# Last stage of a decoder kernel: probabilities transposed by a product with a diagonal of reciprocal row sums, in a new order of the engines

### Which function is being tuned?

```python
x = x + _L0_attn_ref(_layernorm(x), ...)          # before the stage of the change
x = x + _L0_xattn_ref(_layernorm(x), ctx_2048, ctx_2048)
x = x + _L0_ffn_ref(_layernorm(x), L0_ffn_w1, L0_ffn_w2)

def _L0_xattn_ref(q, k, v):                        # d = 512, h = 8 heads
    qh = q.reshape(b * h, d // h, m)
    kh = k.reshape(b * h, d // h, -1)
    vh = v.reshape(b * h, c // h, -1)
    qk = jnp.einsum('bdm,bdn->bmn', qh, kh) * scale
    sm = jax.nn.softmax(qk, axis=-1)
    ret = jnp.einsum('bmn,bcn->bcm', sm, vh)
    return ret.reshape(b, c, m)

# _L0_ffn_ref
h = bitlinear(x, w1)      # rows of x rounded to 255 levels, w1 to -1, 0, 1
h = new_gelu(h)           # 0.5 * h * (1 + tanh(c * (h + 0.044715 * h**3)))
return bitlinear(h, w2)
```

### What was edited?

The row sums' reciprocals no longer scale the 512 columns of a unit. GpSimd scales the identity by them (128 columns, into the new tile over, with four buffers), and PE multiplies the unscaled probabilities by that diagonal, which transposes and scales them at once. The waits between the engines keep their names. The order of the work within a period is rewritten for PE, ACT, GpSimd and DVE: the last probabilities of a tile and blocks 1 to 3 of its first product move to the next period, and pairs of units that stood together are spread between other work. In the diff below, the removed lines of the order of ACT and DVE, and unchanged lines, are left out.

```diff
@@ -1388,6 +1388,7 @@
+            over = tb("over", [P, 4, P])
...
@@ -1479,7 +1480,8 @@
-                        last = pe.transpose(pT[:, k * P:(k + 1) * P], Pb[:, u % 4, k * P:(k + 1) * P], ident)
+                        last = pe.matmul(pT[:, k * P:(k + 1) * P], Pb[:, u % 4, k * P:(k + 1) * P], over[:, u % 4, :],
+                                         start=True, stop=True)
...
@@ -1541,35 +1543,46 @@
-                    cur, nxt, b, c, d = tile(p, 0), tile(p, -1), tile(p, 1), tile(p, 2), tile(p, 3)
-                    for j in range(HC):
-                        t, v = (cur, j + 1) if j + 1 < HC else (nxt, 0)
-                        if t is not None:
-                            scores(t, v)
-                        if j == 0 and b is not None:
-                            values(b)
-                        if j == 1 and d is not None:
-                            product2(d, 1)
-                        if j == 3 and b is not None:
-                            product1(b, 0)
-                            product1(b, 1)
-                        if cur is not None:
-                            probabilities(cur, 2 * j)
-                        if j == 0 and d is not None:
-                            product2(d, 0)
-                        if j == 2 and cur is not None:
-                            ctx_by_key(cur)
-                        if j == 3 and c is not None:
-                            hq_by_channel(c, 0)
-                        if j == 3 and b is not None:
-                            product1(b, 2)
-                            product1(b, 3)
-                        if cur is not None:
-                            probabilities(cur, 2 * j + 1)
-                        if j == 2 and b is not None:
-                            xq_by_channel(b)
-                        if j == 3 and c is not None:
-                            hq_by_channel(c, 1)
+                    nxt, cur, b, c, d = tile(p, -1), tile(p, 0), tile(p, 1), tile(p, 2), tile(p, 3)
+                    if c is not None:
+                        product1(c, 1)
+                    if d is not None:
+                        hq_by_channel(d, 0)
+                    if c is not None:
+                        product1(c, 2)
+                    if b is not None:
+                        probabilities(b, 7)
+                    if c is not None:
+                        product1(c, 3)
+                    if cur is not None:
+                        scores(cur, 1)
+                    if b is not None:
+                        values(b)
+                    if d is not None:
+                        hq_by_channel(d, 1)
+                        product2(d, 0)
+                    if cur is not None:
+                        probabilities(cur, 0)
+                        scores(cur, 2)
+                        probabilities(cur, 1)
+                        probabilities(cur, 2)
+                        scores(cur, 3)
+                    if d is not None:
+                        product2(d, 1)
+                    if cur is not None:
+                        probabilities(cur, 3)
+                        ctx_by_key(cur)
+                        probabilities(cur, 4)
+                    if b is not None:
+                        xq_by_channel(b)
+                    if cur is not None:
+                        probabilities(cur, 5)
+                    if nxt is not None:
+                        scores(nxt, 0)
+                    if b is not None:
+                        product1(b, 0)
+                    if cur is not None:
+                        probabilities(cur, 6)
...
@@ -1626,41 +1639,54 @@
...
+                    nxt, cur, b, c, d = tile(p, -1), tile(p, 0), tile(p, 1), tile(p, 2), tile(p, 3)
+                    if c is not None:
+                        tanhs(c, 0)
+                    if b is not None:
+                        probabilities(b, 7)
+                    if d is not None:
+                        hq_by_channel(d, 0)
+                    if c is not None:
+                        squares(c, 2)
+                    if cur is not None:
+                        exps(cur, 2)
+                        exps(cur, 3)
+                    if c is not None:
+                        tanhs(c, 1)
+                        squares(c, 3)
+                    if d is not None:
+                        hq_by_channel(d, 1)
+                    if cur is not None:
+                        probabilities(cur, 0)
+                    if c is not None:
+                        tanhs(c, 2)
+                    if cur is not None:
+                        probabilities(cur, 1)
+                        exps(cur, 4)
+                        exps(cur, 5)
+                    if c is not None:
+                        tanhs(c, 3)
+                    if cur is not None:
+                        probabilities(cur, 2)
+                        exps(cur, 6)
+                        probabilities(cur, 3)
+                        ctx_by_key(cur)
+                        exps(cur, 7)
+                        probabilities(cur, 4)
+                    if nxt is not None:
+                        context(nxt)
+                    if b is not None:
+                        xq_by_channel(b)
+                    if cur is not None:
+                        probabilities(cur, 5)
+                        probabilities(cur, 6)
+                    if nxt is not None:
+                        exps(nxt, 0)
+                    if b is not None:
+                        squares(b, 0)
+                        squares(b, 1)
+                    if nxt is not None:
+                        exps(nxt, 1)
...
@@ -1676,8 +1702,8 @@
-                    pool.tensor_tensor(Pb[:, u % 4, :], Pb[:, u % 4, :], rsum[:, u:u + 1].to_broadcast([P, 512]),
-                                       ALU.mult).then_inc(sem("Pn"), 1)
+                    pool.tensor_tensor(over[:, u % 4, :], con[:, C_ID * P:(C_ID + 1) * P],
+                                       rsum[:, u:u + 1].to_broadcast([P, P]), ALU.mult).then_inc(sem("Pn"), 1)
...
@@ -1685,17 +1711,24 @@
-                    cur, nxt, b, d = tile(p, 0), tile(p, -1), tile(p, 1), tile(p, 3)
-                    for j in range(HC):
-                        if cur is not None:
-                            normalise(cur, 2 * j)
-                            normalise(cur, 2 * j + 1)
-                        if j == 1 and b is not None:
-                            rstd(b, ve2, rstd2, "2")
-                        if j == 1 and nxt is not None:
-                            rstd(nxt, ve1, rstd1, "1")
-                        if j == 1 and d is not None:
-                            result(d)
+                    nxt, cur, b, d = tile(p, -1), tile(p, 0), tile(p, 1), tile(p, 3)
+                    if cur is not None:
+                        normalise(cur, 0)
+                    if nxt is not None:
+                        rstd(nxt, ve1, rstd1, "1")
+                    if cur is not None:
+                        normalise(cur, 1)
+                    if b is not None:
+                        rstd(b, ve2, rstd2, "2")
+                    if cur is not None:
+                        normalise(cur, 2)
+                        normalise(cur, 3)
+                        normalise(cur, 4)
+                        normalise(cur, 5)
+                        normalise(cur, 6)
+                        normalise(cur, 7)
+                    if d is not None:
+                        result(d)
...
@@ -1805,51 +1838,78 @@
...
+                    nxt, cur, b, c, d = tile(p, -1), tile(p, 0), tile(p, 1), tile(p, 2), tile(p, 3)
+                    if nxt is not None:
+                        statistics(nxt, st1, mv1, ve1, "1", 64.0)
+                    if c is not None:
+                        hidden(c, 1)
+                        cube(c, 0)
+                    if cur is not None:
+                        sum_inverse(cur, 0)
+                    if c is not None:
+                        hidden(c, 2)
+                        cube(c, 1)
+                    if cur is not None:
+                        sum_inverse(cur, 1)
+                    if c is not None:
+                        hidden(c, 3)
+                    if cur is not None:
+                        maximum(cur, 2)
+                        maximum(cur, 3)
+                    if c is not None:
+                        gelu(c, 0)
+                        cube(c, 2)
+                    if cur is not None:
+                        sum_inverse(cur, 2)
+                    if b is not None:
+                        attended(b)
+                    if c is not None:
+                        gelu(c, 1)
+                        gelu_max(c, 0)
+                    if b is not None:
+                        statistics(b, st2, mv2, ve2, "2", 1.0)
+                    if cur is not None:
+                        sum_inverse(cur, 3)
+                        maximum(cur, 4)
```

(39 more changed lines are left out.)

### What does the profiler show before the change?

How to read it: one execution, slowest core, us unless ns; L and a number is a source line. 1 busy time by engine, 2 the same in 40 slices (tenths; PEclk the granted TensorE clock), 3 DMA queues, 4 the chain that set the end, 5 groups by cost and what they waited for, 6 DMA issues and landing times. The chain is left out here.

```text
span 3683.6 us, 63704 instructions
## 1 busy us (share of the span) xinstructions
PE 3429.0 (93%) x19816; PEld 2046.2 (56%) x19846; DVE 2236.5 (61%) x3984; ACT 1744.3 (47%) x4467; POOL 1755.0 (48%) x3100
## 2 busy tenths in 40 slices
PE   5899999999999999999999999999999999677776
PEld 4465566555556565656665666565655566233333
DVE  3555555665555555556556666555655555488887
ACT  2344444444444444444444444444444444365554
POOL 0455555555555555545555555555555554233332
PEclk9999999999999999999999999999999999788887
DMA  3211111112111111112111111121111110400000
GB/s 125 81 52 52 52 52 52 52 42 78 47 52 52 52 52 52 52 61 70 44 46 47 52 52 52 63 75 52 52 52 53 52 52 17 155 16 9 9 9 15
DMA packets 112328, 193.49 MB, mean 53 GB/s; under 512 B 54384, under 2 KB 54512, under 8 KB 101872
## 3 DMA queue, kind: packets, MB, share of 16 engines
q1 hardware_dynamic: 111984, 189.21, 15.2%
HBM read 172.39 MB, written 16.79 MB: 51 GB/s over the span
## 5 line engine op out<-in xcount | busy, mean ns | idle before, releaser
L502 PE MATMUL A<-xt,wqkv_sb 128*128 128x512 f32 x2048 | 993.8, 629 | 10.7 <-DMA cw<-in_convw 9.0
L1014 DVE SCALAR_TENSOR_TENSOR cv<-A,cw,cv 128x511 f32<-128x511 f32 (+2 forms) x768 | 574.0, 747 | 444.4 <-ACT cv L790 426.2
L502 PEld LDWEIGHTS A<-xt,wqkv_sb 128*128 128x128 f32 x2048 | 404.1, 203 | 443.9 <-issue 435.1
L1252 POOL TENSOR_TENSOR gle<-con,cur 128x512 f32<-128x512 f32 x128 | 135.1, 1077 | 1030.0 <-PE A L513 1030.0
L577 PE MATMUL A<-wout_sb,yT 128*128 128x512 f32 x1024 | 463.8, 596 | 11.1 <-ACT yT L858 11.1
L553 PE MATMUL A<-wz_sb,xt 128*128 128x512 f32 x1024 | 458.6, 596 | 14.3 <-DVE cv L1014 7.8
L1279 POOL TENSOR_TENSOR Xs<-Xs,Xd 128x126 f32<-128x126 f32 (+22 forms) x992 | 391.9, 395 | 77.7
L1276 POOL TENSOR_TENSOR Xd<-As,Xs 128x126 f32<-128x126 f32 (+22 forms) x992 | 383.3, 386 | 78.9 <-DVE As L1070 8.2
L804 ACT ACTIVATE th<-cv 128x512 f32<-128x512 f32 x256 | 161.7, 632 | 433.6 <-DVE cv L1014 433.6
L790 ACT ACTIVATE cv<-A,cw 128x512 f32<-128x512 f32 x256 | 175.5, 685 | 366.0 <-PE A L502 348.1
L553 PEld LDWEIGHTS A<-wz_sb,xt 128*128 128x128 f32 x1024 | 191.6, 191 | 250.2 <-issue 250.2
(11 more groups left out here) (183 smaller groups left out, 6416.3 us busy)
## 6 DMA issues: line engine op xcount, KB each, us to landing
wqkv_sb<-in_wqkv SPq DMA_DIRECT2D x64, 1024.0 KB, 6.5
wz_sb<-in_wz SPq DMA_DIRECT2D x32, 1024.0 KB, 7.3
wout_sb<-in_wout SPq DMA_DIRECT2D x32, 1024.0 KB, 6.1
wn<-in_wffn SPq DMA_DIRECT2D x32, 320.0 KB, 3.3
a_x<-in_x SPq DMA_DIRECT2D x4, 1024.0 KB, 5.4
xT_scratch<-xts SPq DMA_DIRECT2D x4, 1024.0 KB, 3.9
xt<-xT_scratch SPq DMA_DIRECT2D x4, 1024.0 KB, 4.9
b_xacc<-in_x SPq DMA_DIRECT2D x4, 1024.0 KB, 5.4
```

Source lines behind the costliest of these rows:

```text
L502: last = pe.matmul(slot(kind, m)[:, :], wqkv_sb[:, k, n * P:(n + 1) * P], xt[:, k, :], start=(k == 0), stop=(k == HC - 1))
L1014: ins = dve.scalar_tensor_tensor(o, slot(kind, m)[:, 0:T - j], cw[:, par, n, TAPS - 1 - j:TAPS - j], o, ALU.mult, ALU.add)
L1252: pool.tensor_tensor(gle[:, c % 2, :, :], le, per_head(cur[:, par, GLOG, c, :]), ALU.mult)\
```

### How long did it take before?

| what | before |
|---|---|
| time, median of 3 runs | 3684.01 us (3678.67 to 3690.62) |
| profiled execution | 3685.38 us, span 3683.6 us |
| PE busy over the span | 3429.0 us (93%) |
| DVE busy | 2236.5 us (61%) |
| ACT busy | 1744.3 us (47%) |
| POOL busy | 1755.0 us (48%) |
| busy share of PE in the last six slices of 92 us, in tenths | 6 7 7 7 7 6 |
| busy share of DVE in them | 4 8 8 8 8 7 |
| clock granted to TensorE in them | 7 8 8 8 8 7 |

### What did the forecast say?

Neither engine was taken as full: the order in which DVE and PE meet sets the period. From 30.7 to 28.3 us a tile, sixteen tiles save 38 us and a later end gives 4 back: 3650 us, between 3622 and 3684.

### Did it help?

Change in run time: -1.5%.

| | before | after |
|---|---|---|
| median | 3687.03 us (4 runs, 3678.67 to 3690.62) | 3632.47 us (4 runs, 3627.06 to 3636.5) |
| ratio | | 0.9854, 95% interval 0.9831 to 0.9877 |
| span of the profiled execution | 3683.6 us | 3632.5 us |

What follows compares the result with a forecast made beforehand.

Steps and rivals of the forecast that it cites:

- The order in which the engines meet sets the period, and spreading DVE's steps shortens it: Last stage: neither DVE (86 of 100 us busy) nor PE (77) is full; the order in which they meet sets the period.
- The period would be 28.3 us: Last stage: a tile goes from 30.7 to 28.3 us, with DVE working 26.4 us and PE near 26.
- PE's added work, 4.4 us a tile: PE's transposes: a group of four goes from 0.60 to about 1.15 us, or 4.4 us more PE work a tile.
- The low clock costs some 2 us of PE work a tile: Last stage: of PE's 23.7 us of work a tile, some 2 us come from the low clock behind its idle time.
- Sixteen tiles save 38 us, and a later end gives back 4: Last stage: sixteen tiles at 28.3 us save 38 us, and a later end of the last tile gives 4 back.
- The way to the other side, 32 us a tile with a lasting wait and low clock: Last stage: PE still waits about 5 us a tile, low clock, second passes on top: 32 us, kernel 3705 us; slower 0.15.

### Why was the prediction right in the outcome, and which of its sizes were off?

The main cause of the 54 us is the new order of the work: with it alone, the kernel took 0.9925 of its time, 28 us less. Before, PE waited 4.39 us a tile for a reciprocal that stood behind 6.9 us of other steps of DVE; the new order spreads these steps. The other 26 us come from the product with the diagonal on top of that order, and half to two thirds of them because GpSimd's passes get narrow and no longer stretch the steps of DVE. In terms of DVE, which is the busiest engine of the stage before, it worked 26.37 us and idled 4.36 of the 30.73 us of a tile before; after, it works 24.57 and idles 2.82 of 27.39 us. These two differences are the 3.34 us of a tile, and over 14 tiles 46 us were saved.

| kernel | time, ratio to before | one tile | DVE works | DVE idle | PE works | clock |
|---|---|---|---|---|---|---|
| before | 3684 us | 30.73 us | 26.37 | 4.36 | 23.40 | 0.83 |
| the change | 3632 us, 0.9854 | 27.39 us | 24.57 | 2.82 | 24.73 | 1.00 |
| new order alone | 3655 us, 0.9925 | 28.89 us | 27.46 | 1.43 | 23.23 | 0.94 |
| diagonal alone | 3713 us, 1.0095 | 32.36 us | 25.21 | 7.15 | 27.01 | 0.91 |
| before, PE's gaps filled with 46 idle transposes | 3666 us, 0.9951 | 29.29 us | 26.08 | 3.21 | 26.35 | 1.00 |
| the change, with GpSimd's wide pass put back | 3645 us, 0.9892 | 28.33 us | 26.78 | 1.55 | 25.05 | 1.00 |
| the change, transposes in one pass, unscaled | 3625 us, 0.9846 | 27.04 us | 24.68 | 2.36 | 21.37 | 1.00 |

Point by point:

- **The order in which the engines meet sets the period, and spreading DVE's steps shortens it.** Right. Before, 6.9 us of other DVE work stood between the maxima of one pair of units and the reciprocals of it, and PE waited 4.39 us a tile for that. With the new order alone, DVE's idle time fell from 4.36 to 1.43 us a tile, and a tile took 28.89 us, although GpSimd's wide passes then stretched DVE's work to 27.46 us.
- **The period would be 28.3 us.** It was 27.39. The sum had DVE's 26.4 us of work and left 1.9 us for waits, without a row for the waits. The term that failed is DVE's work, taken as unchanged: it fell to 24.57 us. About 1.1 us of that is shorter steps, as GpSimd no longer passes over the 128x512 probabilities beside them (the queries' step alone went from 1.24 to 0.54 us), and the rest is steps that follow one another without a pause, whose records overlap. DVE's idle time was 2.82 us and not 1.9, so two errors in part cancelled. From the new order alone to the whole change, DVE's work fell by 2.89 us and its idle time rose by 1.39. With a wide pass put back into the changed kernel, DVE's work rose by 2.21 us and the kernel took 12 to 14 us more.
- **PE's added work, 4.4 us a tile.** PE makes two passes for each product with the diagonal, where a transpose was one. Somewhat high: a group of four went from 0.60 to 1.05 us, or 3.6 us a tile, and PE's busy time in the changed kernel, with the second pass and without it, differs by 3.36 us a tile. That it hides beside DVE was right for the new order: taking the second pass away again shortened a tile by 0.35 us only. In the old order it does not hide. There the diagonal made the kernel slower by 0.95%: PE worked 3.61 us a tile more, still waited 3.10 us for the lump on DVE, and the two groups behind that wait took up to 2.08 us at low clock.
- **The low clock costs some 2 us of PE work a tile.** Right as a size: PE's same work took 23.40 us at a clock of 0.83, and 21.37 us at 1.00 in the changed kernel with one-pass transposes. The clock did rise to 1.00 with the change. What it was worth on the path was left unsaid. With the gaps of PE filled by 46 transposes of no use a tile and everything else as before, the clock was 1.00, a tile took 29.29 us and the kernel 18 us less; the changed kernel is 1.90 us a tile below that, so the clock is not the main cause. This overlaps with the order, whose shorter waits raise the clock too, so it is not a term to be added to the others.
- **Sixteen tiles save 38 us, and a later end gives back 4.** 14 full periods saved 46 us, the end gave back 1.3, and 9.4 us came from the filling of the pipeline up to the second tile's values, which the sum did not have apart. This start is mainly the order's: it took 56.5 us before, 48.4 us with the new order alone and 58.1 us with the diagonal alone. The clock rose there too, from 0.69 to 0.92, but it explains little of this: two kernels in the old order with filled gaps needed 57.6 and 53.8 us for the start at 0.85 and 0.87, and the new order alone 48.4 us at 0.81. No row stood behind the 4 us that a later end was to give back.
- **The way to the other side, 32 us a tile with a lasting wait and low clock.** That is what the diagonal does without the order: 32.36 us a tile, with a wait of 3.10 us and a clock of 0.91. With the new order the longest wait of PE in a tile is 0.78 us, so this way was not taken.
- **Saved in all.** Forecast were 34 us, measured 54. The direction and its main reason, the order, were right; the size was too small by a third, and the measured time lies 10 us inside the lower end of the range, which was wide.

So the two halves need each other. The order alone gives 28 us and then nearly stands at DVE, busy 27.46 of 28.89 us. The diagonal alone costs 31 us. On top of the order it gives another 26 us or so (ratio 0.9925 to 0.9854). Half to two thirds of these is DVE's work beside GpSimd; whether the rest is the operand that PE gets 0.6 us earlier or the clock (0.94 with the order alone, 1.00 with both) stays open.

### What carries over to other kernels?

When two engines are each some 80% busy, look in the timeline for the one long wait of a period, and for the unbroken run of steps on the other engine that it waits out; spreading these steps gave 28 us here, and the shorter pass of GpSimd without it did not pay for PE's second pass. Then add up work and idle time of the busiest engine apart: a second change can pay by taking work off it indirectly, as GpSimd's narrower pass does for DVE, although it puts more work on an engine that has room. In the old order the same change lost 31 us, so it pays to try the two halves of a change apart and together.

### What did the runs show of the hardware?

- **GpSimd passes over 128x512 stretch some DVE steps beside them.** An add and multiply over two SBUF tiles of 128x512 took 0.88 to 1.56 us beside one and 0.68 us otherwise; scaling 128x512 by row values took 1.24 instead of 0.54 us; quantising 128x2048 took 2.01 instead of 1.28 us. Maximum reductions kept their 0.68 us. The Trainium skill (SBUF — State Buffer, section Who interferes with whom) says that a DVE instruction with two SBUF inputs contends with a GpSimd instruction that reads SBUF, that `tensor_scalar` can enter a two-port mode that contends with GpSimd, and that `tensor_reduce` on trn2 never contends. These traces agree, with the numbers just given.
- **Useless transposes hold the clock up.** The clock was at 1.00 over periods in which PE ran 34 transposes of the identity in 3.93 us in place of a wait of 4.39 us, and 12 more ahead of the scores that wait for the context; it was at 0.83 without them. With the filling, the scores that had taken 2.08 us took 1.13. The Trainium skill (TensorE: Matmul & The Clock Gate, Part 4: PE-mode transpose) says that the full clock does not engage for transposes. Here transposes kept a clock that other products had raised, and the measurement decides.
- **A transpose of 128x128 f32 by a general product is two records instead of one,** and four of them take 1.05 us instead of 0.60 at full clock, so less than twice.
